# Four of eight sample tiles go through layers 2 and 3 by themselves, in a recommendation model's forward pass

**Profiler page.** The page is one execution under the profiler, slowest core; times in us unless marked ns, Lnnn a source line. Parts: engine busy times, 40 slices in busy tenths (PEclk is TensorE's granted clock), DMA queues, the critical chain, the costliest instruction groups (busy, mean ns, idle before and its releaser), DMA issues.

```text
span 319.8 us, 8784 instructions
## 1 busy us (share of the span) xinstructions
PE 302.2 (94%) x3600; PEld 252.7 (79%) x3600; DVE 146.8 (46%) x344; ACT 129.4 (40%) x351; POOL 199.9 (63%) x216
## 2 busy tenths in 40 slices
PE   8996999898999799989999999999999999999996
PEld 5674667687788699768888899888889988878895
DVE  4575877844533342624525355244625352541301
ACT  2998496233311454323214455233414542320122
POOL 5777777777777777777777777777777772000000
PEclk9998799999999999999999999999999999999999
DMA  6999622222222222223222223232222221000000
GB/s 200 367 391 369 191 51 61 44 62 57 56 52 55 60 57 52 61 54 60 51 51 58 61 57 61 53 59 52 58 56 57 53 63 27 6 0 2 1 0 3
DMA packets 13852, 24.99 MB, mean 78 GB/s; under 512 B 5754, under 2 KB 7770, under 8 KB 13812
## 3 DMA queue, kind: packets, MB, share of 16 engines
q0 software_dynamic: 6656, 13.64, 19.9%
q1 hardware_dynamic: 6934, 10.76, 9.6%
q10 hardware_dynamic: 222, 0.01, 0.0%
HBM read 23.92 MB, written 0.00 MB: 75 GB/s over the span
## 4 chain that ended last, share of the span: by engine, by line
PE 77%; DMA 8%; issue 4%; DVE 3%; SPq 3%; ACT 2%; POOL 2%; ACTq 0%; DVEq 0%; POOLq 0%
PE acc L444 41%; PE acc L474 12%; PE dots L414 6%; PE turned L400 6%; DMA w_raw<-w 6%; PE flipped L457 4%; PE acc L492 3%; PE acc L389 3%; DMA gathered<-tables,rows_of 2%; SPq L323 2%; POOL gathered L364 2%; PE acc L501 1%; DVE w_lo L738 1%; PE acc L508 1%; DVE wide L765 1%
## 5 line engine op out<-in xcount | busy, mean ns | idle before, releaser
L364 POOL DMA_INDIRECT gathered<-tables,rows_of x208 | 198.4, 954 | 65.3 <-issue 58.2
L444 PE MATMUL acc<-w_hi,s_h 128*128 128x512 f32 x256 | 85.9, 400 | 0.0
L444 PEld LDWEIGHTS acc<-w_hi,s_h 128*128 128x128 f32 x256 | 48.1, 188 | 9.8
L444 PE MATMUL acc<-w_lo,s_h 128*128 128x512 f32 x128 | 50.0, 391 | 0.0
L474 PE MATMUL acc<-s_h,w_hi 128*128 128x256 f32 x256 | 48.9, 285 | 0.1
L444 PE MATMUL acc<-w_hi,xs 128*128 128x512 f32 x128 | 44.8, 405 | 0.4 <-ACT bottom L584 0.4
L474 PEld LDWEIGHTS acc<-s_h,w_hi 128*128 128x128 f32 x256 | 40.3, 189 | 0.9 <-issue 0.5
L642 ACT ACTIVATE s_h<-flipped 128x512 fp32r<-128x512 f32 x32 | 19.0, 598 | 42.2 <-PE flipped L457 41.8
L474 PE MATMUL acc<-s_h,w_lo 128*128 128x256 f32 x128 | 35.7, 279 | 0.0
L400 PE MATMUL turned<-ident,gathered 128*128 128x128 f32 x208 | 32.4, 276 | 3.1 <-DMA gathered<-tables,rows_of 3.1
L414 PE MATMUL dots<-vT 128*26 128x26 f32 x2048 | 28.3, 192 | 5.9 <-issue 2.8
(11 more groups left out here) (56 smaller groups left out, 334.9 us busy)
## 6 DMA issues: line engine op xcount, KB each, us to landing
w_raw<-w SPq DMA_DIRECT2D x17, 512.0 KB, 13.7
gathered<-tables,rows_of POOLq DMA_INDIRECT x208
bw_sb<-bw SPq DMA_DIRECT2D x1, 512.0 KB, 3.8
bias<-biases SPq DMA_DIRECT2D x1, 512.0 KB
pairs<-dots_j SPq DMA_DIRECT2D x16, 10.5 KB
pairs<-dots_j SPq DMA_DIRECT2D x16, 8.2 KB
pairs<-dots_j SPq DMA_DIRECT2D x16, 6.0 KB
pairs<-dots_j SPq DMA_DIRECT2D x13, 3.8 KB
```

The costliest lines, as they stand in the source:

```text
L364: nc.gpsimd.indirect_dma_start(gathered[:, c % RING, :], None, tables, bass.IndirectOffsetOnAxis(ap=rows_of[:, c:c + 1], axis=0)).then_inc ...
L444: last = nc.tensor.matmul(acc[:, i % 2, :], h[:, k, part, :], w[:, at:at + WIDE], start=(k == 0 and f == 0), stop=(k == KCH[n] - 1 and f = ...
```

**Old kernel.**

| | before |
|---|---|
| median of 3 runs | 322.09 us (321.71 to 322.2) |
| the profiled execution's own time | 321.56 us |
| its span in the trace | 319.8 us |
| mean granted TensorE clock | 0.989 |
| TensorE matmul busy | 302.2 us, 94% |
| VectorE, ScalarE, GpSimd busy | 46%, 40%, 63% |
| share of TensorE in the chain that ended last | 77% |

**Task.**

```python
x = numerical_input                                  # [1024, 13]
for w, b in bot_params: x = relu(x @ w.T + b)        # 512, 256, 128
emb = vmap(lambda tbl, idx: tbl[idx])(emb_tables, categorical_inputs.T)
concat = [x, emb]                                    # [1024, 27, 128]
inter = einsum("bnd,bmd->bnm", concat, concat)
y = [x, lower triangle of inter, 0]                  # [1024, 480]
for w, b in top_params[:-1]: y = relu(y @ w.T + b)   # 1024, 1024, 512, 256
return y @ w.T + b                                   # 1
```

**Change tried.** Tiles 0, 1, 6 and 7 go through layers 2 and 3 in the manner of layers 0 and 1: samples stationary, 256 weight columns moving, three more blocks per tile that are copied out and flipped. Tiles 2 to 5 stay in two pairs. A half's dots are issued in two steps of 32 products. The 13 gathers of a half are turned in groups of 4, 4, 4 and 1 instead of 4, 3, 3 and 3. The index arithmetic is done for the first tile first. ScalarE issues some of the feature moves of tiles 3 and 5 too. The orders of TensorE, ScalarE and VectorE are new; TensorE's is shown.

```diff
-TURNS = (4, 3, 3, 3)
+TURNS = (4, 4, 4, 1)
+INDEX_PARTS = (slice(0, 2 * COLS), slice(2 * COLS, 2 * COLS * TILES))
-SPLIT_MOVES = ((0, 1), (1, 1), (7, 1))
+SPLIT_MOVES = ((0, 1), (1, 1), (3, 1), (5, 1), (7, 1))
-GROUPS = ((0,1),(2,3),(4,5),(6,7))
+GROUPS = ((0,), (1,), (2, 3), (4, 5), (6,), (7,))
-BLOCKS = [(0, 0), (0, 512), (1, 0), (1, 512)]
+BLOCKS = [(0, 0, 512), (0, 512, 512), (1, 0, 512), (1, 512, 512), (2, 0, 256), (2, 256, 256), (3, 0, 256)]
+def piece_order():
...
+        if alone(t):
+            order += [(t, 4, 0), (t, 5, 0), (t, 4, 1), (t, 5, 1), (t, 6, 0)]
+            order += [(t + 1, 1, 0)] if t + 1 < TILES else []
+            order += [(t, 6, 1)]
+            order += [(t + 1, 0, 0)] if t + 1 < TILES else []
 PE_PLAN = """
-    bbbbbbbbbbbTbbTbbTTdbbbbTbbTbbbTbTdTbbbTmzTmmTfmfmmTdTmmmTTdmmmTmmfTfmmffTTmmmmTmmmmTfTdfTuuduTu
-    TuuuuqTTqqmymdfmmTmfTTmTmdmmmmmmfmTmTTffmmmTfTmmmmmfmTdufTuTudTuuuTuTTqudqqmmyTfmmmTfTmTmdmmTmmm
-    TTmfmmfTmfdTfmmmmmTmmTTmfdfuuTuuTuuuTTuqdTqqmmTyfTmmmTmfdmmmmmmfmmmffmmfmmmmmmfmufuuuuuuuqqqy
+    bbbbbbbbbTbbbbbbTbbbbTTdTbbbTbdbTbTbdbdbTmzTmmTfTmmmmfmdmmmmfTfTdmTmmTTdfdmmfTmmfmmTyTfmmdmTmfTm
+    mmmmTdTffddmmTmTmffTTmmTmdfmymTmfdTmmmTfTmddmmmmTmmfmTffmTmfmTmmmmmmfdTdfTTuTuduuduuuuqTTqqTmyTmT
+    mfdmdmmTfmTTmdmdmmmTmmfTmfTfmTmmmdfdmmmmTfmTTufTudTduuuuuuTTqqqTmmydmfmmTTmmTfdmmmTmfmdmfdmmmffm
+    mmfmmyfmmfmmmmmmfmmfmmmffmmfy
-            def dot(t, h):
+            def dot(t, h, part):
...
-                for a in range(QROWS):
+                for a in range(QROWS // 2 * part, QROWS // 2 * (part + 1)):
...
-                last.then_inc(dots_done, 1)
+                if part == 1:
+                    last.then_inc(dots_done, 1)
 def flip(t, i):
...
-                for c in range(WIDE // P):
+                for c in range(BLOCKS[i][2] // P):
 def high(t, i):
...
+                if n == 2:
+                    if i == 4 and g > 0:
+                        act.wait_ge(last_done, g)
+                    for c in range(2):
+                        v = V_UNIT + m // P + c
+                        nc.scalar.activation(relu[:, c, m // 2:m // 2 + P], flipped[:, i % 2, c * P:(c + 1) * P],
+                                             ACT.Relu, bias=vec[:, v:v + 1]).then_inc(alone_out, 1)
+                    act.wait_ge(alone_out, 4 * [k for k in range(TILES) if alone(k)].index(t) + 2 * (i - 3))
+                    nc.scalar.copy(s_h1[:, chunks, 0, :], relu[:, :, m // 2:m // 2 + P]).then_inc(hi_done, 1)
+                    return
```

More of the change, by code:

```diff
@@ L108, with alone @@
[L108 to L120, removed]
+PAIR_GROUPS = [g for g, group in enumerate(GROUPS) if len(group) == 2]
+GROUP_N = 2 * P
+def alone(t):
+    return len(GROUPS[GROUP_OF[t][0]]) == 1
@@ new lines @@
+BLOCKS = [(0, 0, 512), (0, 512, 512), (1, 0, 512), (1, 512, 512), (2, 0, 256), (2, 256, 256), (3, 0, 256)]
+LAST_BLOCK = len(BLOCKS) - 1
+BLOCK_PIECES = [[(0, 1), (1, 4)], [(0, 1), (1, 4)], [(0, 2), (2, 4), (4, 6), (6, 8)], [(0, 2), (2, 4), (4, 6), (6, 8)],
+                [(0, 4), (4, 8)], [(0, 4), (4, 8)], [(0, 2), (2, 4)]]
+BLOCK_LIST = [(t, i) for t in range(TILES) for i in range(len(BLOCKS) if alone(t) else 4)]
+BLOCK_NO = {block: k for k, block in enumerate(BLOCK_LIST)}
+HIDDEN_LIST = [(t, i) for t, i in BLOCK_LIST if i < LAST_BLOCK]
@@ new lines, with earlier @@
+HIDDEN_NO = {block: k for k, block in enumerate(HIDDEN_LIST)}
+def earlier(t, i):
+    if i >= 2:
+        return t, i - 2
+    if t == 0:
+        return None
+    return t - 1, ((6, 5) if alone(t - 1) else (2, 3))[i]
+def piece_order():
+    order = []
+    for t in range(TILES):
+        g, u = GROUP_OF[t]
+        if t > 0 and alone(t - 1):
+            order += [(t, 0, 1), (t, 1, 1)]
+        elif t > 0 and u == 0:
+            order += [(t, 0, 0), (t, 0, 1), (t, 1, 0), (t, 1, 1)]
+        else:
+            order += [(t, 0, 0), (t, 1, 0), (t, 0, 1), (t, 1, 1)]
+        order += [(t, i, p) for i, p in [(2, 0), (2, 1), (3, 0), (3, 1), (2, 2), (2, 3), (3, 2), (3, 3)]]
+        if alone(t):
[3 more added lines that the diff above has]
+            order += [(t + 1, 0, 0)] if t + 1 < TILES else []
+    return order
@@ L124 @@
+PIECES = piece_order()
+LOW_OF_PIECE = {(2, 0): 0, (3, 0): 0, (2, 2): 1, (4, 0): 2, (5, 0): 2, (4, 1): 3, (6, 0): 4, (6, 1): 5}
 UNITS = TOP[2] // P
@@ L136 @@
 PE_PLAN = """
-    bbbbbbbbbbbTbbTbbTTdbbbbTbbTbbbTbTdTbbbTmzTmmTfmfmmTdTmmmTTdmmmTmmfTfmmffTTmmmmTmmmmTfTdfTuuduTu
-    TuuuuqTTqqmymdfmmTmfTTmTmdmmmmmmfmTmTTffmmmTfTmmmmmfmTdufTuTudTuuuTuTTqudqqmmyTfmmmTfTmTmdmmTmmm
-    TTmfmmfTmfdTfmmmmmTmmTTmfdfuuTuuTuuuTTuqdTqqmmTyfTmmmTmfdmmmmmmfmmmffmmfmmmmmmfmufuuuuuuuqqqy
+    bbbbbbbbbTbbbbbbTbbbbTTdTbbbTbdbTbTbdbdbTmzTmmTfTmmmmfmdmmmmfTfTdmTmmTTdfdmmfTmmfmmTyTfmmdmTmfTm
+    mmmmTdTffddmmTmTmffTmmTmdfmymTmfdTmmmTfTmddmmmmTmmfmTffmTmfmTmmmmmmfdTdfTTuTuduuduuuuqTTqqTmyTmT
+    mfdmdmmTfmTTmdmdmmmTmmfTmfTfmTmmmdfdmmmmTfmTTufTudTduuuuuuTTqqqTmmydmfmmTTmmTfdmmmTmfmdmfdmmmffm
+    mmfmmyfmmfmmmmmmfmmfmmmffmmfy
 """
 ACT_PLAN = """
-    rrhwhwwhrwwhwwhrwbbwhrvwwhwhvwwshereeewwrwhvhrwwhrvwwbwheeMeerwsvwbhhvHsHeveeebveeMeebsHvHsHHvvH
-    evHeeebbVeeVveeUUVUVUsvRRyeHeeesbHvveeeebsHvHHsvHHveeHeebvVbeeVeeUUvVUvsVUeReReebyHsvHveeeebsvHH
-    vsHeHeeebvvHeHeeebVVvsUUVUvVUeReeRevyHsvHeeMeesHHHHHHVVUUVUVURRy
+    rhrwhwwhwrwhwwhwrhbwbwrwhwwhrvwwshrvwwhwwhhrvweeervewbhhwwerMeeewsvbhHvsHHHveeeebvHeeMHeevsbRRyv
+    HsHvevHHeeebbeeeveHHvsRRysHeveeebHveeMeebsHvHHsHvHeHveevebVVeeeebUUVUVUsvRRyvHseeeebvHveeMeebsHv
+    HHsvHeeeebHvHveeVeeVbUUVsUVUvRRvyHsvHeeeevHHeeeMeHHsRRyHHHHHHRRy
 """
 DVE_PLAN = """
-    rrlrlrlllrrllrvlrlrlrvllhllereereslvrrllhrlvrlllleereervlsllvlcllocsloveeeeveeceecvsooccsovovccv
-    oeeeeoveeeeuuuuvsceeoecvesoveeeeccsovcvoocsvococeeeoveeveeeuuvusueeeecvocsvoeeeevccsvococsoevoee
-    ecvcoeeoeevsuuvuueveeecvocsoeeeecscocoocococouuuu
+    rrllrlrlllrrvlrllrlrllrlrhrlslvllhrrvllrerveeerllrleeeelvlsllclvolclsoccvooeeevecveoeceeocscvocs
+    voccveeeooeveceeceovocscvcsoeeeevoeeeeccsvocoocvsoccoveevoeeeeeeuuuuvsvcvocseeeeoveeceecvsocvooc
+    soeeeecvocvoveeeeuusuuvcocsvvoeeeecocoeeececoosccococococcooc
 """
@@ L157 @@
 HALVES = [(t, h) for t in range(TILES) for h in range(2)]
-BLOCK_LIST = [(t, i) for t in range(TILES) for i in range(NW)]
-UNIT_LIST = [(g, m) for g in range(len(GROUPS)) for m in range(UNITS)]
+UNIT_LIST = [(g, m) for g in PAIR_GROUPS for m in range(UNITS)]
 END_LIST = [(g, m) for g in range(len(GROUPS)) for m in range(ENDS)]
@@ L244, in build @@
         lo_done = sem("lo_done")
+        alone_out = sem("alone_out")
         units_half = sem("units_half")
@@ L290, in weights_whole, with y_sum, units_before, ends_before @@
             return w_hi_act, n + 1 - sum(m < n for m in HIGH_ON_DVE)
+        def y_sum(g):
+            return acc[:, 1, 0:2] if g in PAIR_GROUPS else flipped[:, 0, 2 * P:2 * P + 1]
+        def units_before(g):
+            return UNITS * len([k for k in PAIR_GROUPS if k < g])
+        def ends_before(g):
+            return ENDS * len([k for k in PAIR_GROUPS if k < g])
+        def layer_in(n):
+            return (xs, s_h1, s_h2[:, :, :, 0:P], s_h1)[n]
         def unit_in_bank(m, g):
@@ L363, in _ @@
                         pool.sem_inc(part_free, 1)
+                    if c in (INDEX_PARTS[0].start, INDEX_PARTS[1].start):
+                        pool.wait_ge(idx_steps, 4 if c == 0 else 8)
                     nc.gpsimd.indirect_dma_start(
@@ L402, in turn @@
                 last.then_inc(turn_done, 1)
-            def dot(t, h):
[L405 to L410, removed]
-                for a in range(QROWS):
+            def dot(t, h, part):
+                if part == 0:
+                    pe.wait_ge(vT_dve, 4 * t + 2 * h + 2)
+                    pe.wait_ge(vT_act, 4 * t + 2 * h + 2)
+                    pe.wait_ge(vT_bottom, 2 * t + h + 1)
+                    if t > 0:
+                        pe.wait_ge(big_act, 2 * t + h - 1)
+                        pe.wait_ge(big_dve, 2 * t + h - 1)
+                for a in range(QROWS // 2 * part, QROWS // 2 * (part + 1)):
                     for q in range(QUAD):
@@ L416, in dot @@
                                                 tile_position=(0, 32 * q))
-                last.then_inc(dots_done, 1)
+                if part == 1:
+                    last.then_inc(dots_done, 1)
             def piece(t, i, p):
[L420 to L423, removed]
+                n, m, cols = BLOCKS[i]
+                if p == 0 and (t, i) == (0, 0):
                     pe.wait_ge(*bottom_read(len(BOT_ORDER) - 1))
                     pe.wait_ge(*bottom_read(len(BOT_ORDER) - 2))
-                elif p == 0 and t > 0:
+                elif p == 0 and earlier(t, i) is not None:
                     g = GROUP_OF[t - 1][0]
-                    if GROUP_OF[t][0] == g:
-                        pe.wait_ge(wide_copied, NW * t + i - 1)
+                    if i >= 2 or GROUP_OF[t][0] == g or alone(t - 1):
```

(119 more changed lines are left out.)

5 lines of the change are left out of this document (removed).

**Predicted.** TensorE was taken to bound the kernel once the top MLP begins at about 52 us. 322.1 + 2.6 + 1.5 - 2.5 - 1.5 - 0.8 = 321.4 us, and another half microsecond from new orders gave 320.9, range 317.5 to 324.0.

**Effect.** The edit cost 2.6% of the run time.

The changed kernel takes 331.24 us (median of 4 runs, 329.22 to 332.42) against 322.14 us: 1.0263 of the time before, with a 95% interval from 1.0226 to 1.030. By the medians it is 9.1 us slower (by the ratio 8.5); the forecast was 320.9 us. The profiled execution took 332.42 us, the upper end of the runs, with a span of 330.6 us, so the traces differ by 10.8 us.

What follows compares the result with a forecast made beforehand.

Steps and rivals of the forecast that it cites:

- the new round trip through copy, flip, relu, high and low part: Tile 7's layers 2 and 3 at the end: 2 us of added gaps, less 0.5 us, so plus 1.5 us.
- TensorE bounds the kernel: Once the top MLP has begun at about 52 us, only the work on TensorE and its few gaps count.
- The products of layers 2 and 3 cost the same either way: Layers 2 and 3: a lone tile needs exactly half the 256-column products of a pair; 12 take 1.38 us.
- The flips add 2.6 us: Layers 2 and 3 of four lone tiles: six new transposes each, 24 in all, add 2.6 us.
- The longer end adds 1.5 us: End of kernel, tile 7: one more dependent round, 2 us of gaps less 0.5 for a single tile's last layer.
- Tile 0's layers 2 and 3 fill the thin stretch and win 1.5 us: From 80 to 120 us: tile 0 no longer waits for tile 1, recovering about 1.5 of 2.5 us.
- The top MLP begins 0.8 us sooner: Start of the top MLP: earlier first gathers and the small last turn bring it about 0.8 us forward.
- Halving the bursts of dots wins 2.5 us of their 5.9 us of idle time: Gaps before the dots: halved bursts with products between the halves should recover about 2.5 of 5.9 us.
- The small parts cost nothing, or win: Turns, index arithmetic, dots: no cost was booked; earlier first gathers and the small last turn gave about 0.8 us.

Runs made afterwards that it cites:

- the old lead-in put back: Changed kernel with the three engines' orders of the kernel before, up to the first piece of layer 0 of tile 0: 330.09 us against 322.93.
- the small parts alone: Kernel before, all pairs and orders kept, with turns of 4, 4, 4 and 1, two-part index arithmetic and two-step dots: 325.63 us against 322.13.

**Why the prediction was wrong.**

The main cause of the 9.1 us is the tiles that go alone through layers 2 and 3. With only tiles 6 and 7 alone, in the old orders up to the end, the kernel took 329.42 us, against 325.63 for the same kernel with all tiles paired, so 3.8 us; their traces differ by 4.5 us, 1.3 for 12 added transposes and 3.2 for longer waits on copies, low parts and relus. For tiles 0 and 1 the size is less sure. With only them alone in the old orders it took 327.75 us, 2.1 more than with all paired, not clear of the noise; with them paired again in the changed kernel (old orders up to their last layer) it took 326.13 us, against 330.09 with only the old lead-in put back, so 4.0 us, of which the traces, of one execution each, show 1.5. In the changed kernel's trace the 24 added transposes of 0.109 us make 2.6 us, and TensorE's waits within layers 2 and 3 grew from 1.0 to 6.3 us.

Two more things stand beside it. Turns of 4, 4, 4 and 1, index arithmetic in two parts and dots in two steps, with all else as before, cost 3.5 us; the changed orders of the middle tiles give about 4 us back: with tiles 6 and 7 alone in both, the kernel that has them took 326.13 us against 322.93 for the kernel before, the one that hasn't 329.42 against 322.13.

The step of the prediction that failed is where it counted the new round trip through copy, flip, relu, high and low part. It priced it once, as 1.5 us at tile 7's end. For tiles 1 and 6 it put it at nothing, and for tile 0 it booked a gain of 1.5 us. Each of the four tiles pays it, with waits on the low part of 0.72, 0.48, 0.96 and 0.97 us, besides those on copies.

Point by point:

- *TensorE bounds the kernel.* Right. It is busy for 94% of the span before and after.
- *The products of layers 2 and 3 cost the same either way.* Right: 24 products with samples stationary take 2.83 us in the chain after, 12 with weights stationary 1.38. The Trainium skill, page "TensorE: Matmul & The Clock Gate", section "Back-to-back issue gap", gives an isolated gap of columns / 2.4 + 2.5 ns, which is an estimate of 109 ns for 256 columns and 216 for 512, and about 131 ns for 512 columns in a stream of products. The trace has 115 to 118 ns for 256 columns and 230 for 512 in a row of products. The measurement decides.
- *The flips add 2.6 us.* Right as work: two take 0.23 and four 0.44 us. All flips together, each counted up to the next product's start, grew by 5.2 us; the count holds waits behind them, as at 292.2 and at 322.2 us, where four flips take 2.08 us each time instead of 0.44.
- *The longer end adds 1.5 us.* The mechanism was right and the size was off. 3.8 us less 1.3 of flips leave 2.5 us by the runs, and idle time behind 280 us grew from 3.7 to 7.0 us. The forecast priced tile 7's end; tile 6 pays the same wait at its own end, at 294.3 us (0.96 us on the low part), with tile 7's layer 0 pieces standing behind it in the order.
- *Tile 0's layers 2 and 3 fill the thin stretch and win 1.5 us.* This step failed, in sign. Tiles 0 and 1 alone are a loss by the runs, 4.0 us in the changed orders and 2.1 in the old ones, and in no run a gain. The stretch from 80 to 120 us did become fuller, 38.27 busy us instead of 37.52, but what fills it includes the flips and 256-column pieces that wait: at 94.7 us a piece waits 0.72 us for the low part, and at 96.2 a flip waits 0.52 for the copy. Earlier work brings little when the pairs kept TensorE almost as busy.
- *The top MLP begins 0.8 us sooner.* This failed too. The first gather does start sooner, at 3.9 us instead of 4.6, but the top MLP's first product starts at 55.7 us instead of 51.7, and the first piece that needs the dots at 61.4 instead of 55.7. In this trace the bottom MLP's products take 41.0 us instead of 36.4, and TensorE's clock stood at the 1.2 GHz level from 36.0 to 49.7 us. But with the old lead-in put back the kernel still took 330.09 us against 322.93 for the kernel before on the same chip, 7.2 us more instead of 9.1, and that gain isn't clear of the noise.
- *Halving the bursts of dots wins 2.5 us of their 5.9 us of idle time.* Right in direction, but not by the mechanism alone. The idle time before dots fell by 1.7 us, to 4.2; the largest gap, inside a step of 32, stayed, 1.5 us before and 1.9 after. The dots in all fell from 31.3 to 27.0 us, as their products followed each other faster too. Where the two steps stand apart, a step of 32 products mostly takes 0.66 us. Right behind each other, as in the kernel with all tiles paired, they mostly take 0.54 and 1.2 us, and all dots 32.6 us. So the gain is in setting other work between the steps, and part of it only makes good what the small parts cost.
- *The small parts cost nothing, or win.* Assumed, and the small last turn was counted as part of the 0.8 us. Turns of 4, 4, 4 and 1, split index arithmetic and dots back to back alone took 325.63 against 322.13 us.

The parts can't simply be added. The turn's wait for gathers near the end, 1.4 us in the kernel with the small parts alone, is gone in the changed kernel, where no turn waits for a gather. What the new lead-in costs stays open, 1.9 us by the runs and not clear of the noise. Nor is the longer stretch at the lower clock in the changed kernel's trace shown to explain its time: another execution of it had a mean granted clock of 0.995 instead of 0.973 and took 332.42 us as well.

**What to carry to other kernels.**

When an engine is nearly full, work made available earlier is worth only the idle time it replaces, while every round trip through other engines that it adds is paid wherever too little independent work stands behind it. Price each dependent round at every place where it occurs, not only at the last tile. Before regrouping transfers into steps, ask which transfer the last step that matters now waits for: one late step that takes a larger share of the arrivals can cost more than the smaller one behind it saves.

**What the runs showed of the hardware.**

The lower clock level can outlast the gap that it follows. Windows from 30 us, before and after:

```profile
30.00:36.00 6.00, 4.98 (x12) 3.46 (x12) 5.70 (x17) 2.01 (x8) 4.76 (x5) 0.50 1.00 332
36.00:40.00 4.00, 4.00 (x21) 2.88 (x19) 3.11 (x7) 3.37 (x5) 2.83 (x3) 0.96 0.27 67
40.00:50.00 10.00, 9.21 (x165) 7.09 (x164) 8.16 (x21) 7.27 (x16) 7.69 (x8) 1.00 0.27 57
```

```profile
30.00:36.00 6.00, 4.16 (x84) 3.32 (x83) 5.07 (x9) 5.34 (x11) 4.48 (x6) 1.00 0.99 333
36.00:40.00 4.00, 4.00 (x11) 2.73 (x10) 2.76 (x5) 1.86 (x2) 3.08 (x4) 0.50 0.29 71
40.00:50.00 10.00, 10.00 (x90) 7.18 (x89) 4.10 (x13) 5.73 (x18) 7.56 (x9) 0.52 0.28 58
```

After a stretch with 1.84 us idle, the changed kernel stayed at the 1.2 GHz level (granted clock 0.50) from 36.0 to 49.7 us while TensorE was busy all the time. Before, the level lasted 6.8 us. The busy row says nothing of this; the clock column does, and the products: one of the bottom MLP's with 256 columns takes 0.43 us from start to start at this level and 0.22 at 2.4 GHz.

A burst of small dots starts fast and then slows: in most halves of the kernel with the small parts alone the first 32 products took 0.54 us and the next 32 took 1.2 us, while in the changed kernel, with other products between them, most steps of 32 took 0.66. And GpSimd issues one gather of 128 rows each 1.25 us while the ring has room, 208 of them in 261 us in the kernel before, which makes it a second bound close behind TensorE. In the changed kernel it once waited 7.3 us for room, and the last gather started at 272.7 us instead of 265.2.
